# A graph network on one core: the sum over edges one slot behind the filters instead of two

### What is the reference?

```python
h = jnp.maximum(_layernorm(x, axis=-1), 0.0)
# layer 0, r = h, e = A = adj
g = jnp.exp(coeff * diff * diff)                     # 64 Gaussians of each edge value
h = ssp(jnp.einsum('bijg,fg->bijf', g, W1) + b1)
Wf = jnp.einsum('bijf,gf->bijg', h, W2) + b2
rf = jnp.einsum('bjd,fd->bjf', r, Wa)
Wf = Wf * A[:, :, :, None]
y = jnp.einsum('bjf,bijf->bif', rf, Wf * A[:, :, :, None])
y = ssp(jnp.einsum('bif,df->bid', y, Wd1) + bd1)
y = jnp.einsum('bid,ed->bie', y, Wd2) + bd2
x = x + y
# layer 1, on the layernorm of x: two steps of
h = jax.nn.swish(jnp.einsum('bij,bjd->bid', adj, h) @ W + b)
```

### Which lines change?

The pair that is summed in a slot is the one whose messages are made one pair of slots earlier, where it was two. The sum of a batch then ends in slot 8, and its copy to `yT` stands in slot 0 of the next step, where it stood in slot 1. The instructions and their sizes are the same.

```diff
         def scatter_tile(b, t):
 
-            return (b + -3, t - 2) if t >= 2 else (b + -4, t + TILES - 2)
+            return (b + -3, t)
 
@@ VectorE, step(b) @@
                 for t in range(TILES):
                     e, u = filter_tile(b, t)
-                    if t == 1 and (b + -4).within(NB):
+                    if t == 0 and (b + -4).within(NB):
                         sum_out(b + -4)
                     if t % 2 == 1:
 
```

### What does the profiler show before the change?

The page is one execution under the profiler, slowest core; times in us unless marked ns, Lnnn a source line. Parts: engine busy times, 40 slices in busy tenths (PEclk is TensorE's granted clock), DMA queues, the critical chain, the costliest instruction groups (busy, mean ns, idle before and its releaser), DMA issues.

```text
span 827.4 us, 20898 instructions
## 1 busy us (share of the span) xinstructions
PE 763.5 (92%) x5638; PEld 664.6 (80%) x5638; DVE 678.2 (82%) x2865; ACT 671.5 (81%) x1377; POOL 484.1 (59%) x707
## 2 busy tenths in 40 slices
PE   3799999999999999999999999999999999999972
PEld 2578888888888888888888888888888888888762
DVE  3778888888888888888888888888888888988662
ACT  2577888888898888889889888888988888888853
POOL 4745665765567566556756655675665567655110
PEclk9999999999999999999999999999999999999985
DMA  3111121112112111111211211212021111101100
GB/s 105 40 43 52 53 60 37 47 59 60 37 59 60 45 38 59 60 37 59 60 50 33 59 60 37 59 59 58 26 60 59 49 48 52 46 27 44 53 8 13
DMA packets 46882, 40.67 MB, mean 49 GB/s; under 512 B 4784, under 2 KB 38192, under 8 KB 46768
## 3 DMA queue, kind: packets, MB, share of 16 engines
q1 hardware_dynamic: 46768, 39.35, 16.0%
HBM read 34.81 MB, written 4.52 MB: 48 GB/s over the span
## 4 chain that ended last, share of the span: by engine, by line
PE 87%; ACT 5%; DVE 4%; issue 3%; DMA 0%; POOL 0%; ACTq 0%; SPq 0%; DVEq 0%; POOLq 0%
PE psT L320 41%; PE psY L320 18%; PE psM L320 13%; PE psX L320 11%; ACT KG L765 1%; ACT rf L816 1%; PE psM L413 1%; PE psM L402 1%; PE psX L389 1%; DVE Wsc L520 1%; DVE zsig L562 1%; DVE msg L528 1%; DMA cst<-in_packed 0%; DVE parts L608 0%; ACT zexp L738 0%
## 5 line engine op out<-in xcount | busy, mean ns | idle before, releaser
L320 PE MATMUL psT<-parts,Q 128*128 128x384 f32 (+1 forms) x1280 | 268.8, 332 | 9.0 <-DVE Wsc L520 5.5
L520 DVE SCALAR_TENSOR_TENSOR Wsc<-KG,cst,psT 128x128 f32<-128x128 f32 x640 | 195.8, 343 | 73.3 <-ACT KG L765 68.4
L879 POOL TENSOR_TENSOR Q<-Qbeg,Qend 128x640 fp32r<-128x640 f16 x128 | 182.0, 1444 | 101.9 <-DVE Qend L539 100.6
L320 PEld LDWEIGHTS psT<-wT,hid 128*128 128x128 f32 x1280 | 168.7, 190 | 56.9 <-issue 56.1
L320 PE MATMUL psT<-wT,hid 128*128 128x128 f32 x1280 | 208.0, 285 | 1.0 <-DVE msg L528 0.4
L320 PEld LDWEIGHTS psT<-parts,Q 128*128 128x128 f32 x1280 | 193.0, 192 | 12.2 <-DVE Wsc L520 4.2
L765 ACT ACTIVATE KG<-psT 128x512 f32<-128x512 f32 x320 | 188.8, 590 | 10.4 <-PE psT L320 10.0
L320 PE MATMUL psY<-Wsc,msg 128*128 128x128 f32 x1280 | 196.7, 276 | 0.0
L528 DVE SCALAR_TENSOR_TENSOR msg<-psT,eT,KG 128x128 f32<-128x128 f32 x640 | 193.3, 343 | 1.5 <-PE psT L320 1.3
L320 PEld LDWEIGHTS psY<-Wsc,msg 128*128 128x128 f32 x1280 | 170.9, 192 | 1.6
L861 POOL TENSOR_SCALAR tt<-mv 128x2 f32<-128x2 f32 x64 | 22.7, 354 | 189.9 <-DVE mv L510 187.6
(11 more groups left out here) (90 smaller groups left out, 1202.9 us busy)
## 6 DMA issues: line engine op xcount, KB each, us to landing
eb<-edge_values SPq DMA_DIRECT2D x128, 160.0 KB, 3.1
xin<-in_x SPq DMA_DIRECT2D x32, 128.0 KB, 3.0
adjin<-in_adj SPq DMA_DIRECT2D x32, 128.0 KB, 3.0
xpost<-in_x SPq DMA_DIRECT2D x32, 128.0 KB, 3.0
out<-res SPq DMA_DIRECT2D x32, 128.0 KB, 2.8
edge_values<-erow SPq DMA_DIRECT2D x64, 5.0 KB
cst<-in_packed SPq DMA_DIRECT2D x1, 582.5 KB, 4.0
iota<-in_slots SPq DMA_DIRECT2D x1, 320.0 KB, 5.2
```

Of the source, the lines that this page charges most:

```text
L320: return nc.tensor.matmul(o, a, b, start=start, stop=stop)
L520: v.scalar_tensor_tensor(Wsc[b.p4][:, t * P:(t + 1) * P], KG[b.p4][:, t, 0, :], tcol[:, t:t + 1], psT[:, bank(b, t), 1, :], ALU.is_equal, ...
L879: g.tensor_tensor(Q[m.p2][:, part], Qbeg[:, part], Qend[:, part], ALU.subtract)\
```

### What were the times without the change?

| | before |
|---|---|
| time, median of 3 | 828.19 us |
| profiled execution, time | 829.8 us |
| profiled execution, span | 827.4 us |
| TensorE matmul busy | 763.5 us (92%) |
| VectorE busy | 678.2 us (82%) |
| ScalarE busy | 671.5 us (81%) |
| GpSimd busy | 484.1 us (59%) |
| chain that ended last, TensorE's share | 87% |
| TensorE granted clock, mean | 0.981 |

### Faster or slower?

The edit cost 3.6% of the run time.

The kernel after takes 858.73 us (858.11 to 859.93, 4 runs) against 828.22 us before: the ratio is 1.0363, 95% interval 1.0348 to 1.0379. It is slower by 30.5 us. The profiled execution took 858.11 us, with a span of 856.3 us.

What follows compares the result with a forecast made beforehand. TensorE was taken to set the pace, busy 193.72 of 200 us. 32 pairs times (0.45 + 0.2) gave 20.8 us; 828.2 + 20.8 is 849, less a little for overlapping waits: 847 us, 834 to 860 in 8 cases of 10.

Steps and rivals of the forecast that it cites:

- main mechanism: In slot 0 the first product also needs the copy of the last sum, which VectorE now issues behind the messages.
- The even step's slot 0: Copy could run from 439.93 to 440.20, TensorE would come to the sum at 439.76: a stall of about 0.45 us.
- small stalls in the other slots: Outside slot 0, first message ready within 0.1 us of the scatter or before; these stalls are taken off slot 0's.
- The odd step's slot 0: Copy ends 427.45, TensorE there at 427.05: 0.4 us on paper, counted about 0.2 as the even step's stall allows catching up.
- Only waits change: For the whole kernel: the instructions stay the same, so the change alters only waits; no size given.
- 0.65 us in 32 pairs: Slot 0 stalls of 0.45 + 0.2 us per pair of steps, over 32 pairs: 20.8 us, nothing saved.
- batch of some 12.3 us: TensorE's time per batch before the change, with about 0.4 us of it idle.
- The way to the other side: Slot 0's stall gives VectorE and ScalarE lead, later waits vanish, among them before the adjacency product: about 827 us.

### Why was the prediction right, and which of its terms were off?

The change made the kernel slower by 30.5 us, 828.2 to 858.7 (ratio 1.0363, interval 1.0348 to 1.0379). The prediction was 847 us with a range of 834 to 860: direction, main mechanism and range held, and the size was two thirds of what was measured (about 19 us of 30.5). The result lies 1.3 us inside the upper end of the range, since both terms that were off were too small. The sizes below are lengths of slots, from TensorE's first weight load in a pair of tiles to that in the next; a pair of steps, an even and an odd one, went from 24.03 to 25.05 us.

**The main cause.** In slot 0 TensorE cannot start the sum of the next batch before VectorE has copied out the finished one, and after the change VectorE comes to that copy only behind the two messages of the slot before. With this wait taken away (the copy then reads a constant, and the sum is left out) the kernel took 842.7 us in place of 858.7. With only the place of the copy changed, ahead of the messages, it took 843.7 us. Starting from a kernel that waited for neither messages nor copy (835.4 us), the wait for the copy alone added 23.2 us (858.5 us).

**The even step's slot 0, foreseen at 0.45 us.** Right in size: by the trace before, the copy would end at 440.20 where TensorE came at 439.76. With TensorE's waits for new messages taken away, the slot was 0.43 us longer than with the copy's wait gone as well (2.57 against 2.14 us). In the kernel after only 0.19 us of it shows there, because 0.24 us is waited for earlier, for messages in slots 6 and 8 of the odd step. The prediction said so: small stalls in the other slots are taken off the one in slot 0. That is also why taking away the message waits alone gained nothing (858.5 us): TensorE arrived 0.24 us sooner and waited 0.24 us longer.

**The odd step's slot 0, put at 0.2 us: this step failed.** The trace before said 0.4 us (the copy could end at 427.45, TensorE came at 427.05). I took half of it off, on the argument that the stall in the even step lets VectorE and ScalarE catch up. It measured 0.36 us in the kernel after, and 0.39 with the message waits gone. ScalarE did gain a lead, and gave it back in the same step, where it waits for TensorE itself. In slot 2 of an even step it waits for TensorE's product `psX` before it copies `erow`: 0.77 us before the change and 1.18 us after it. In slot 6 its copy `KG` waits for TensorE's filters, 0.22 us, where it had no such wait before. From there on its work stands as far behind TensorE as before the change. First the kernel before, slot 8 of an even step:

```profile
423.65 0.60 PEld L320 LDWEIGHTS psT<-parts,Q 128*128 128x128 f32 x4
...
425.39 0.59 ACT L765 ACTIVATE KG<-psT 128x512 f32<-128x512 f32 x1
```

Then the kernel after, slots 2, 6 and 8 of an even step:

```profile
432.52 0.27 ACT L786 ACTIVATE erow<-psX 10x128 f32<-10x128 f32 x1 [1.18 <-PE psX L389]
...
438.08 0.60 ACT L765 ACTIVATE KG<-psT 128x512 f32<-128x512 f32 x1 [0.22 <-PE psT L320]
...
438.32 0.59 PEld L320 LDWEIGHTS psT<-parts,Q 128*128 128x128 f32 x4
...
440.06 0.59 ACT L765 ACTIVATE KG<-psT 128x512 f32<-128x512 f32 x1
```

The copy at 440.06 is 1.74 us behind the start of that slot (438.32), and it was 1.74 us behind before the change too (425.39 and 423.65). Over the whole run ScalarE's wait before `erow` rose from 30.5 to 61.1 us. A lead is worth something only up to the next place where the engine that leads must wait for the one that is late.

**"Only waits change": this left out the third cause.** The instructions are the same, but one product changed its place. The bias product of 0.22 us (`psY` from `adjQ` and `rfb`) goes with the first scatter and went from slot 2 to slot 0. Between slot 2 and slot 6 of the odd step TensorE now has 0.21 us less to do, while the work of the other engines that starts from a product in slot 2 and ends in ScalarE's copy of `rf` is as long as before: 8.36 us before the change and 8.38 us after it (427.11 - 418.73). So TensorE comes 0.23 us sooner to slot 8's adjacency product, for which that copy was already last (0.77 us waited before the change). Time that TensorE saved in slot 2 was waited away in slots 6 and 8, and the same 0.21 us was added to slot 0. Putting only this product back into slot 2 took the kernel from 858.7 to 852.4 us. With the waits for the copy and for new messages both gone it took the kernel from 835.4 to 828.0 us, the time before the change.

**The sum, put right.** Per pair of steps, from slot lengths: 0.23 us for the moved product, 0.24 for messages in slots 6 and 8, 0.19 and 0.36 for the copy. That is 1.02 us, and in some 30 pairs the 30.5 us. The prediction had 0.65 us in 32 pairs and took a little off. With 0.4 in place of 0.2 and the moved product's 0.22 it would have had 1.07. Its batch of some 12.3 us was 12.0 us (24.03 for two), which changes nothing in the sum.

**The way to the other side** was that slot 0's stall would be given back by fewer waits later, above all before the adjacency product. It was not: that product's listed wait is nearly the same in the kernel after (19.7 us in all, against 20.9 before), because what it waits for is started by TensorE's own product in slot 2 of the same step, and comes 8.4 us behind it in both kernels.

VectorE's `zsig` is part of that work. In the odd step it took 1.21 us before and 1.45 us after, where it takes 0.42 us in the even step, and in both kernels it ended 0.28 us after the first of GpSimd's two `Q` instructions, which runs beside it (after: `Q` from 422.57 to 423.98, `zsig` from 422.82 to 424.26). Its growth by 0.24 us is an effect of the moved product and not a cause of its own: `zsig` starts behind VectorE's `ds`, which waits for a product of TensorE, and its end keeps to `Q`, so a TensorE that comes sooner only makes it longer. With the bias product back in slot 2 it took 1.22 us. The Trainium skill's page "SBUF — State Buffer", section "SBUF: two separate sides", says that a VectorE instruction with both inputs in SBUF and a GpSimd instruction that reads SBUF exclude each other for the whole instruction; the trace agrees in that `zsig` ended only behind the first `Q`, after 1.21 and 1.45 us in place of 0.42. Whether the other 0.79 us (1.21 against 0.42) cost time, in both kernels alike, was not tested.

**Left open.** A second accumulator for `psY` should also take the copy's wait away, and was not tried. The Trainium skill's page "PSUM — Partial Sum Buffer", section "PSUM bank collisions raise a hardware error", has it that TensorE must not write a bank while VectorE reads the same 32 partitions of it, whatever the columns; no run here shows it. By that rule the second accumulator, which like the first has all 128 partitions, would need another bank than the first.

### What carries over to other kernels?

When a pipeline is made shorter by a stage, look for the one copy or reset that frees the accumulator, and see where it stands in its engine's order: here 15 us (858.7 against 843.7) hung on whether a copy of 0.28 us stood behind two messages or ahead of them. Compare whole paths between the two engines, from the product that starts both to the place where they meet; a product that moves off the shorter of two such paths saves nothing where it left (0.21 us of work became 0.23 us of waiting), and still costs its length where it goes. And several waits in a row on the same lagging engine act as one: removing the earlier ones moved their 0.24 us to the last.

### What did the runs show that I had not expected?

The waits that the trace lists on `psY` in the kernel after (23.0 us) do not tell what each is worth. The entry for messages is the larger (13.3 us, against 9.7 for the copy), and removing it gained 0.2 us, while removing the smaller one gained 16 us. Busy time did not tell either: TensorE was busy 193.26 of 200 us in the kernel after and 193.72 before, while a pair of steps went from 24.03 to 25.05 us.
